# Depthwise convolution by image tiles of 8 x 16 in place of even and odd row shifts, with preparation in pieces and another load of the statistics

## The chip, the cores and the metric

The kernel runs on one Trainium2 chip (trn2), on all 8 of its cores. Each core runs the same program, launched once, with its own order of the images. The metric is device time in microseconds of the slowest core.

## What is computed

The reference takes x of (16, 96, 56, 56) through four blocks. Only the first two are touched by the change:

```python
x = x + _L0_conv_ref(_ln_c(x), ...)   # depthwise 31x31 and 5x5, each with batch norm, summed
t = _to_tokens(x)
t = t + _L0_ffn_ref(_ln_t(t), ...)    # 96 -> 384 -> 96, sign weights, 8-bit clips by groups of the batch
x = _from_tokens(t, x)
x = x + _L1_conv_ref(_ln_c(x), ...)   # attention in 7x7 windows with a bias by relative position
t = _to_tokens(x)
t = t + _L1_ffn_ref(_ln_t(t), ...)    # four experts, two taken for each token
```

`_ln_c` normalizes over the 96 channels at each pixel. `_dw_conv_bn` convolves each channel by itself and normalizes it by mean and variance over all 16 images, so every core convolves all 16 images of all channels and keeps six of them.

## The kernel before

A core goes through stages, each a block of its own with all engines meeting between them: `norm_statistics`, `convolve`, `ffn_first`, `ffn_second`, `ffn_join`, `attention`, `moe_gates`, `moe_experts`.

`norm_statistics` (L135) reads x in 24 chunks of four channels. A chunk is 112 rows of pixels (two image rows of 56 columns, put at partitions 0 and 72 of 128, `PITCH`) by 448 columns (16 images by 28 row pairs). SyncE loads it as two transfers of 56 partitions (L192) in a ring of four buffers, whose padding rows are cleared first (L231, L262). TensorE sums x through an identity product (L249, and from chunk 17 on over a pair that VectorE has added, L252), ScalarE squares (L210), VectorE adds two of the four squares (L303), GpSimd the other two (L241). In between VectorE lays the taps, split in a high and a low half-precision part, into lines (`taps_lines`), makes sums of taps (`taps_sums`), and prepares the weights of the feed-forward and attention stages (`between`, L293). ScalarE stores the lines to memory. The end is mean, variance, root and reciprocal (L309 to L316).

`convolve` (L320) goes over 96 channels in a software pipeline: `staggered` (L14) gives every stage of a channel a lag in steps, and on each engine the stages of one step stand in the order of its list. A matrix of taps (128 x 128, a band) is a window of the line of taps, read with one element of shift a partition, so that loading it is one transfer from memory of 128 rows of 2952 half-precision elements (`load_taps`, L116, two of them, high and low), and a vertical shift is another window. Image rows are taken as even and odd pairs: `qr_bank` takes the even pairs by one set of matrices and the odd ones by another, `p_bank` takes their sum by the sum of taps, and the odd result is p minus q minus r. Each product is made three times (high by high, high by low, low by high, L466 to L468), so TensorE has 96 products a channel: 27 for q, 24 and three for one missing column for r, 15 for the 5 x 5 kernel, 27 for p, and beside them two small ones for the means (L518). SyncE loads x_c in a ring of four (L131), taps in a ring of three (L120, L122), the latter after `conv_done` of three channels before. VectorE normalizes (L564, L568) and makes the low halves (L574, L576); ScalarE the high halves (L528, L530) and the copies out of PSUM (L536, L543); GpSimd adds pairs (L433), q and r (L441, L443), and the result (L449 to L458). VectorE then takes bn_stats (L590, L591), averages over partitions by TensorE, works out variance and gain in short steps and scales into x1 (L627).

`ffn_second` (L924) goes over 42 tiles of 448 tokens. TensorE makes a layer of 384 (L975, L976), ScalarE the Gelu (L1003) into `h` (ring of two), VectorE clips it to a high half (L1024) and makes 924 of 1344 elements of the low half (L1028), GpSimd clips (L1063) and makes the other 420 (L1065). TensorE takes both halves through the second layer (L985, L986), and ScalarE adds the bias.

## Time and profile before

| | us |
|---|---|
| median of the two runs shown | 2097.79 |
| lowest and highest | 2085.84, 2109.74 |
| the profiled execution | 2087.58 |
| its span, slowest core (core 6 of 8) | 2085.9 |
| the fastest core's span | 2053.1 |
| TensorE, weight load, VectorE, ScalarE, GpSimd busy | 1713.5, 1370.0, 1377.9, 859.7, 930.7 |
| statistics | 0 to 126 |
| convolution, first to last product | 138.5 to 1161.7 |
| first feed-forward layer | 1179 to 1280 |
| second | 1280 to 1458 |
| attention | 1470 to 1880 |
| experts | 1880 to 2086 |

The busy times are of the whole span; which engine decides differs from stage to stage, since the stages do not overlap but for loads made ahead. A stage is read by what its waiting engines wait for. The times of the table's lower half are from the span's start.

### The profile page before, as it was taken

The page shows a single profiled execution, that of the slowest core. Times are in us where ns is not written, and L with a number is a line of the kernel's source. Part 1 is how long each engine was busy: PE and PEld are TensorE (multiplying, and loading weights), DVE is VectorE, ACT ScalarE, POOL GpSimd, SP SyncE. Part 2 cuts the span into 40 slices and gives each one's busy share as a digit, 9 for nine tenths or more (in the row PEclk, how much of TensorE's full clock was granted, in tenths as well). Part 3 has the DMA queues.
Part 4 walks back from the last instruction along what each step waited for, and adds up shares of the span by engine and source line. Part 5 has one row for each costly group of instructions (what it writes and reads, how often), then busy time and mean ns, then how long its engine had stood idle before and what let it go on. Part 6 is the DMA issues. An engine that isn't in the chain of part 4 may idle for free. (4 is left out here: it accounts for less than half of the span.)

```text
span 2085.9 us, 43498 instructions; the slowest of 8 cores (2053.1 to 2085.9 us)
## 1 busy us (share of the span) xinstructions
PE 1713.5 (82%) x16602; PEld 1370.0 (66%) x16602; DVE 1377.9 (66%) x3307; ACT 859.7 (41%) x1487; POOL 930.7 (45%) x1178
## 2 busy tenths in 40 slices
PE   6658788988989999989889597666588888589998
PEld 2348787888888888888888453333366666475665
DVE  7953454556755555655546597765699888576887
ACT  2421222222222222222222364544387777457776
POOL 5732333334533443434333584887244444432333
PEclk9889999999999999999999798997699889758999
DMA  8899979999888999999897000000000000002221
GB/s 202 209 219 213 212 188 243 225 229 235 220 218 240 237 241 224 249 234 227 214 220 208 1 1 1 0 0 1 1 2 3 2 2 2 2 2 64 63 59 50
DMA packets 176144, 269.23 MB, mean 129 GB/s; under 512 B 13092, under 2 KB 147752, under 8 KB 175714
## 3 DMA queue, kind: packets, MB, share of 16 engines
q1 hardware_dynamic: 173432, 262.46, 50.6%
q10 hardware_dynamic: 2506, 3.99, 0.8%
q8 instruction: 133, 2.18, 0.4%
q14 instruction: 73, 0.60, 0.1%
HBM read 261.72 MB, written 4.69 MB: 128 GB/s over the span
## 5 line engine op out<-in xcount | busy, mean ns | idle before, releaser
L466 PE MATMUL p_qr_bank<-p_x_hi,taps 128*128 128x208 f16 (+5 forms) x1728 | 440.2, 261 | 17.8 <-DVE p_x_lo L574 17.8
L467 PE MATMUL p_qr_bank<-p_x_lo,taps 128*128 128x208 f16 (+5 forms) x1728 | 445.5, 262 | 0.0
L468 PE MATMUL p_qr_bank<-p_x_hi,taps 128*128 128x208 f16 (+5 forms) x1728 | 439.6, 261 | 0.0
L564 DVE TENSOR_TENSOR p_cent<-x_c,pix_mean 128x448 f32<-128x448 f32 x96 | 68.5, 713 | 325.6 <-DMA x_c<-in_x_pix 325.5
L441 POOL TENSOR_TENSOR p_q_plus_r<-p_qr 128x224 f32<-128x224 f32 x96 | 62.3, 649 | 419.4 <-ACT p_qr L536 419.4
L528 ACT ACTIVATE p_x_hi<-p_norm 128x448 f16<-128x448 f32 x96 | 55.4, 577 | 451.0 <-DVE p_norm L568 449.2
L466 PE MATMUL p_p_bank<-p_s_hi,sum_taps 128*128 128x176 f16 (+4 forms) x864 | 211.5, 247 | 0.0
L467 PE MATMUL p_p_bank<-p_s_lo,sum_taps 128*128 128x176 f16 (+4 forms) x864 | 210.4, 247 | 0.0
L468 PE MATMUL p_p_bank<-p_s_hi,sum_taps 128*128 128x176 f16 (+4 forms) x864 | 209.2, 247 | 0.0
L466 PEld LDWEIGHTS p_qr_bank<-p_x_hi,taps 128*128 128x128 f16 x1728 | 179.5, 104 | 22.7 <-issue 18.5
L1689 POOL TENSOR_TENSOR a_p_lo<-a_p_f,a_p_hi 128x384 f16<-128x384 f32 x128 | 114.3, 913 | 157.2 <-ACT a_p_f L1556 156.5
L468 PEld LDWEIGHTS p_qr_bank<-p_x_hi,taps 128*128 128x128 f16 x1728 | 176.6, 102 | 4.3
L467 PEld LDWEIGHTS p_qr_bank<-p_x_lo,taps 128*128 128x128 f16 x1728 | 175.0, 102 | 4.0
L553 ACT ACTIVATE p_small_part<-p_y_small,p_offset,p_gain 128x168 f32<-128x168 f32 x96 | 50.6, 527 | 283.2 <-DVE p_offset L624 283.2
L433 POOL TENSOR_TENSOR p_pair_sum<-p_norm 128x224 f32<-128x224 f32 x96 | 59.2, 616 | 210.2 <-DVE p_norm L568 210.1
L2140 DVE TENSOR_TENSOR m_h_lo<-m_h,m_h_hi 128x1176 f16<-128x1176 f32 x64 | 129.1, 2017 | 32.3 <-ACT m_h_hi L2130 32.3
L518 PE MATMUL p_means<-p_part,p_average 128*128 128x16 f32 x192 | 37.0, 269 | 120.2 <-DVE p_whole L598 114.8
L2160 POOL TENSOR_TENSOR x<-x,m_y 96x392 f32<-96x392 f32 x64 | 65.8, 1028 | 153.0 <-DVE m_y L2148 153.0
L466 PE MATMUL p_small<-p_x_hi,taps 128*128 128x208 f16 (+2 forms) x480 | 133.5, 278 | 0.0
L468 PE MATMUL p_small<-p_x_hi,taps 128*128 128x208 f16 (+2 forms) x480 | 133.1, 277 | 0.0
L467 PE MATMUL p_small<-p_x_lo,taps 128*128 128x208 f16 (+2 forms) x480 | 133.1, 277 | 0.0
L518 PEld LDWEIGHTS p_means<-p_part,p_average 128*128 128x128 f32 x192 | 31.0, 203 | 132.8 <-issue 132.7
(358 smaller groups left out, 5154.5 us busy)
## 6 DMA issues: line engine op xcount, KB each, us to landing
taps<-lines SPq DMA_DIRECT2D x192, 738.0 KB, 8.7
sum_taps<-sum_lines SPq DMA_DIRECT2D x96, 576.0 KB, 13.2
p_x_in<-in_x_pix SPq DMA_DIRECT2D x48, 392.0 KB
x_c<-in_x_pix SPq DMA_DIRECT2D x192, 98.0 KB
m_gates<-gates SPq DMA_DIRECT2D x16, 588.0 KB, 4.0
x<-in_x_rev SPq DMA_DIRECT2D x12, 672.0 KB, 16.3
out<-x SPq DMA_DIRECT2D x16, 147.0 KB, 3.3
a_index<-in_rel_index ACTq DMA_DIRECT2D x1, 1200.5 KB
```

The lines of the kernel that those rows point to most:

```text
L433: pool.tensor_tensor(by_batch(pair_sum[:, v, :]), pairs[:, 0], pairs[:, 1], ALU.add).then_inc(paired, 1)
L441: pool.tensor_tensor(by_batch(q_plus_r[:, v, :]), q, r[:, :, 1:HALF_ROWS + 1], ALU.add).then_inc(qr_added, 1)
L466: pe.matmul(out, t_hi, hi, start=first, stop=False)
L467: pe.matmul(out, t_hi, lo, start=False, stop=False)
L468: return pe.matmul(out, t_lo, hi, start=False, stop=last)
L518: pe.matmul(means[:, 0:16], average[:], part[:], start=True, stop=True).then_inc(averaged, 1)
L528: act.activation(x_hi[:, v, :], norm[:, v, :], ACT.Copy).then_inc(hi_made, 1)
L553: act.activation(small_part[:, v, :], y_small[:, c % KEPT, 0:SCOLS], ACT.Identity, scale=gain[:, v, 1:2], bias=offset[:, v, :]).then_inc(s ...
L564: dve.tensor_tensor(cent[:], x_c[:, u, :], pix_mean[:], ALU.subtract).then_inc(centred, 1)
L1689: pool.tensor_tensor(p_lo[:, u, bank].rearrange("p h q -> p (h q)"), p_f[:, u, bank], p_hi[:, u, bank].rearrange("p h q -> p (h q)"), ALU. ...
L2140: dve.tensor_tensor(h_lo[:, s % 4], h[:, u], h_hi[:, s % 4], ALU.subtract).then_inc(lo_made[u], 1)
L2160: pool.tensor_tensor(tile_of(T * i + v), tile_of(T * i + v), y[:, u, :], ALU.add).then_inc(added[u], 1)
```

## The change

Statistics. x lies in memory as 24 chunks of 128 rows with the padding already in it, so a row of a chunk is 7168 bytes in one piece. The first four chunks, which fill the ring, are loaded whole (L189); from the fifth on two transfers of 56 rows leave the padding out (L193), and nothing is cleared. All squares are added by VectorE, two channels at a time (L295), and folded at the end; every second chunk has two channels added before the product. Mean and squared mean go to ScalarE (L228, L229), which loads the table of the root ahead (L231). The preparation of weights is cut in pieces that stand after single chunks, and the spreading of attention's heads goes to ScalarE. Two transfers of lines and two of the small kernel's lines are stored; there are no sums of taps.

Convolution. The image is cut in tiles of 8 rows by 16 columns, whose 128 pixels stand on the partitions; a column of the operand is one tile of one image (4 column blocks by 7 row blocks by 16 images, 448). A 31 x 31 kernel then reaches two row blocks and one column block away, so it is fifteen block shifts (L311), each a 128 x 128 matrix. VectorE and ScalarE spread the taps into these matrices (L588, L678) out of a transfer of 128 rows of 1920 elements (L121), which ScalarE issues. The normalized image is moved into tiles by transfers from SBUF to SBUF (L423), and the result of six images back into rows (L410), four column blocks by two parities for each pair of channels. The 5 x 5 kernel works on rows as before (L539). Channels go in pairs through everything but the products.

Second feed-forward stage. `h` has a ring of three. VectorE clips the first third to a high half and the last third in place, ScalarE makes the middle third's high half by a second Gelu (L1113), low halves are made for 896 elements, and the last third goes through the second layer as one full-precision product (L1097). GpSimd has no part.

Attention's biases are placed by SyncE during the convolution. The core of the diff:

```diff
-        for parity in range(2):
-            sp.dma_start(x_in[PITCH * parity:PITCH * parity + HW, n % XRING],
-                         x_pix[n * CH:(n + 1) * CH, HW * parity:HW * (parity + 1), :].rearrange("c p n -> p c n")
-                         ).then_inc(x_loaded[n % XRING], 16)
+        if n < XRING:
+            sp.dma_start(x_in[:, n % XRING], x_pix[n]).then_inc(x_loaded[n % XRING], 16)
+        else:
+            for parity in range(2):
+                rows = slice(PITCH * parity, PITCH * parity + HW)
+                sp.dma_start(x_in[rows, n % XRING], x_pix[n, rows]).then_inc(x_loaded[n % XRING], 16)
...
-        for c in range(SPLIT):
-            before(dve, sq_summed, n * SPLIT + c)
-            dve.tensor_tensor(total_sq[:], total_sq[:], x_sq[:, n % SQRING, c], ALU.add).then_inc(sq_summed, 1)
+        for c in range(0, CH, 2):
+            before(dve, sq_summed, (n * CH + c) // 2)
+            dve.tensor_tensor(total_sq[:], total_sq[:], x_sq[:, n % SQRING, c:c + 2], ALU.add).then_inc(sq_summed, 1)
...
+BLOCK_SHIFTS = [(a, b) for b in (0, -1, 1) for a in (0, -1, 1, -2, 2)]
+PREPARE, MOVE, SPREAD, CONVOLVE, MOMENTS, VARIANCE, FINISH = 0, 1, 3, 4, 5, 6, 7
...
+def large_kernel(c):
+    n, v = c // 2, c % 2
+    pe.wait_ge(hi_spread, c + 1)
+    pe.wait_ge(lo_spread, c + 1)
+    pe.wait_ge(x_moved[n % RING], MOVES * 16 * (n // RING + 1))
+    before(pe, y_copied, c - 1, 2)
...
+    for k, (a, b) in enumerate(BLOCK_SHIFTS):
+        cols = lambda s, t: t[:, max(0, s[1]):CBLOCKS + min(0, s[1]), max(0, s[0]) * B:(RBLOCKS + min(0, s[0])) * B]
+        mm = three_products(cols((-a, -b), out), matrices[:, c % 2, 0, a + 2, b + 1, :], matrices[:, c % 2, 1, a + 2, b + 1, :],
+                            cols((a, b), hi), cols((a, b), lo), k == 0, k == len(BLOCK_SHIFTS) - 1)
...
+staggered(C, [(first_of_pair(halves), PREPARE), (spread_high, SPREAD), (end_of_pair(finish), FINISH), (copy_large, CONVOLVE),
+              (copy_small, CONVOLVE), (load_next_taps, SPREAD), (end_of_pair(deviation), VARIANCE)])
...
+staggered(C, [(first_of_pair(prepare), PREPARE), (moments, MOMENTS), (first_of_pair(low_halves), PREPARE), (spread_low, SPREAD),
+              (end_of_pair(finish), FINISH), (end_of_pair(variance), VARIANCE), (prepare_weights, 0)])
...
-        for m in range(MT):
+        for m in range(HALVED):
...
+        pe.wait_ge(clipped, t + 1)
+        pe.matmul(y2[:, t % 2, 0:TOKENS], w2_last[:], h[:, t % RINGH, HALVED, :], start=False, stop=True).then_inc(through, 1)
```

TensorE, before, where the small kernel of a channel ends and the product with the sums begins (x_hi and x_lo are the halves of the normalized image, 16 x 13 is images by row pairs):

```order
L468 MATMUL p2_small<-p2_x_hi,taps0 128x16x13
L466 MATMUL p2_small<-p2_x_hi,taps0 128x16x14
L467 MATMUL p2_small<-p2_x_lo,taps0 128x16x14
L468 MATMUL p2_small<-p2_x_hi,taps0 128x16x14
L466 MATMUL p2_p_bank<-p2_s_hi,sum_taps0 128x224
L467 MATMUL p2_p_bank<-p2_s_lo,sum_taps0 128x224
L468 MATMUL p2_p_bank<-p2_s_hi,sum_taps0 128x224
```

And now, where the large kernel of a channel ends and its small one begins (3 x 80 is column blocks by row blocks and images):

```order
L514 MATMUL p2_large<-tile_x,p2_matrices 128x3x80
L515 MATMUL p2_large<-tile_x,p2_matrices 128x3x80
L516 MATMUL p2_large<-tile_x,p2_matrices 128x3x80
L514 MATMUL p2_small<-p2_pix_x,small_taps1 128x448
L515 MATMUL p2_small<-p2_pix_x,small_taps1 128x448
L516 MATMUL p2_small<-p2_pix_x,small_taps1 128x448
L514 MATMUL p2_small<-p2_pix_x,small_taps1 128x336
```

The products with sums of taps are gone, the columns of a product are 240 to 448 for the large kernel where they were 160 to 224, and the matrices come from a buffer that other engines write.

ScalarE, before, one channel of the convolution (the high halves of x and of the pair sum, the finish of another channel, the two copies out of PSUM, the root):

```order
L528 ACTIVATE p2_x_hi<-p2_norm 128x448
L530 ACTIVATE p2_s_hi<-p2_pair_sum 128x224
L553 ACTIVATE p2_small_part<-p2_y_small,p2_offset,p2_gain 128x168
L536 ACTIVATE p2_qr<-p2_qr_bank 128x464
L543 ACTIVATE p2_y_small<-p2_small 128x448
L547 ACTIVATE p2_dev<-p2_wvar,p2_eps 128x2
```

And now, one pair of channels:

```order
L575 ACTIVATE p2_pix_x<-p2_norm 128x2x4x112
L588 ACTIVATE p2_matrices<-taps1 128x1920
L642 ACTIVATE p2_small_part<-p2_y_small,p2_offset,p2_gain 128x4x42 x2
L609 ACTIVATE p2_y<-p2_large 128x336
L610 ACTIVATE p2_y<-p2_large,p2_in_tile 128x112
L620 ACTIVATE p2_y_small<-p2_small,p2_in_image 128x448
L121 DMA taps1<-lines 128x1x1920 x2
L588 ACTIVATE p2_matrices<-taps2 128x1920
L609 ACTIVATE p2_y<-p2_large 128x336
L610 ACTIVATE p2_y<-p2_large,p2_in_tile 128x112
L620 ACTIVATE p2_y_small<-p2_small,p2_in_image 128x448
L121 DMA taps2<-lines 128x1x1920 x2
```

The spread of a channel's high taps stands ahead of the copies of the channel before it, and behind each copy out of the small kernel stand two transfers of taps.

SyncE, before, one channel:

```order
L131 DMA x_c<-in_x_pix 56x448 x2
L120 DMA taps0<-lines 128x2952 x2
L122 DMA sum_taps0<-sum_lines 128x9x256
```

And now, one pair of channels:

```order
L410 DMA p2_y_rows<-p2_y 16x8x42 x6
L410 DMA p2_y_rows<-p2_y 8x8x42 x2
L128 DMA small_taps0<-small_lines 128x4x416
L136 DMA x_c<-in_x_pix 128x896
L423 DMA tile_x<-p2_pix_x 64x1x448 x6
L423 DMA tile_x<-p2_pix_x 32x1x448 x2
```

Taps have left SyncE's queue, and sixteen moves inside SBUF have come to it.

## Rows read from the trace of the kernel before

**Rows 1.** Stretches of core 6: busy us of each engine, PEclk, DMA share, GB/s.

```profile
0.00:126.00 126.00, 80.94 (x192) 35.98 (x192) 104.97 (x139) 44.29 (x28) 77.89 (x65) 0.93 0.89 209
400.00:600.00 200.00, 175.78 (x1851) 165.89 (x1848) 120.94 (x383) 47.41 (x110) 84.59 (x132) 0.97 0.95 228
603.00:607.00 4.00, 4.00 (x27) 3.57 (x26) 1.25 (x2) 0.10 (x2) 2.73 (x6) 0.50 0.97 334
614.00:618.00 4.00, 4.00 (x48) 3.96 (x47) 1.38 (x4) 0.97 (x2) 2.99 (x5) 1.00 0.72 224
```

**Rows 2.** Waits: engine, line, for whom, us in total, times, longest.

```profile
DVE p_cent L564 <- DMA x_c<-in_x_pix: 325.5, 81, 15.2
```

**Rows 3.** The DMA view of 400 to 1100 us.

```profile
DMA  9989999899996998899998999889898999897989
...
q1 hardware_dynamic: 107332, 159.67, 91.0%
...
taps<-lines SPq DMA_DIRECT2D x133, 738.0 KB, 8.5
sum_taps<-sum_lines SPq DMA_DIRECT2D x66, 576.0 KB, 12.5
x_c<-in_x_pix SPq DMA_DIRECT2D x134, 98.0 KB
x<-in_x_rev SPq DMA_DIRECT2D x9, 672.0 KB, 16.4
```

**Rows 4.** TensorE in order of time near 602 and 614 us: start, us.

```profile
602.01 0.58 PE L518 MATMUL p_means<-p_part,p_average 128*128 128x16 f32 x2 [4.11 <-DVE p_whole L598]
...
609.66 0.35 PE L466 MATMUL p_small<-p_x_hi,taps 128*128 128x448 f16 x1
609.85 0.35 PE L467 MATMUL p_small<-p_x_lo,taps 128*128 128x448 f16 x1
...
613.85 0.26 PE L466 MATMUL p_qr_bank<-p_x_hi,taps 128*128 128x224 f16 x1
613.95 0.26 PE L467 MATMUL p_qr_bank<-p_x_lo,taps 128*128 128x224 f16 x1
```

**Rows 5.** Products of L466: ns min/median/max, first and last start.

```profile
L466 PE MATMUL p_qr_bank<-p_x_hi,taps x1728: 190/255/405, 138.5 to 1157.4; 128*128 128x224 f16 x192
...
L466 PE MATMUL p_p_bank<-p_s_hi,sum_taps x864: 230/247/261, 147.3 to 1161.5; 128*128 128x176 f16 x39, 128*128 128x208 f16 x38, 128*128 128x160 f16 x38, 128*128 128x192 f16 x38
```

**Rows 6.** Groups by line and form: busy us, mean ns, idle before.

```profile
L564 DVE TENSOR_TENSOR p_cent<-x_c,pix_mean 128x448 f32<-128x448 f32 x96 | 68.5, 713 | 325.6 <-DMA x_c<-in_x_pix 325.5
...
L528 ACT ACTIVATE p_x_hi<-p_norm 128x448 f16<-128x448 f32 x96 | 55.4, 577 | 451.0 <-DVE p_norm L568 449.2 <-PE p_p_bank L468 1.8
...
L303 DVE TENSOR_TENSOR p_total_sq<-p_total_sq,p_x_sq 128x448 f32<-128x448 f32 x48 | 48.8, 1017 | 13.4 <-ACT p_x_sq L210 11.6
...
L210 ACT ACTIVATE p_x_sq<-p_x_in 128x1792 f32<-128x1792 f32 x24 | 40.5, 1696 | 68.7 <-DMA p_x_in<-in_x_pix 35.2 <-DVE p_total_sq L303 32.2 <-POOL p_pool_sq L241 0.8
```

**Rows 7.** SyncE's queue in order of time: start, us of the issues.

```profile
421.53 7.40 SPq L131 DMA_DIRECT2D x_c<-in_x_pix  x2
428.98 1.78 SPq L120 DMA_DIRECT2D taps<-lines  x2
```

**Rows 8.** Tile f_h: ns min/median/max, first and last start.

```profile
L1003 ACT ACTIVATE f_h<-f_y,f_scale x42: 1374/1381/1383, 1283.9 to 1444.7; 128x1344 f32<-128x1344 f32 x42
L1024 DVE TENSOR_SCALAR f_h_hi<-f_h x42: 842/1002/1476, 1285.4 to 1446.2; 128x1344 f16<-128x1344 f32 x42
L1028 DVE SCALAR_TENSOR_TENSOR f_h_lo<-f_h,f_h_hi x42: 1100/1103/1369, 1286.3 to 1447.5; 128x924 f16<-128x924 f32 x42
L1063 POOL TENSOR_SCALAR f_h<-f_h x42: 1247/2580/3352, 1286.4 to 1449.4; 128x420 f32<-128x420 f32 x42
L1065 POOL TENSOR_TENSOR f_h_lo<-f_h,f_h_hi x42: 977/1197/1982, 1289.0 to 1450.7; 128x420 f16<-128x420 f32 x42
```

**Rows 9.** Full-precision products in order of time in the statistics.

```profile
22.66 3.27 PE L249 MATMUL p_total<-p_x_in,ident 128*128 128x448 f32 x8 [1.63 <-DMA p_x_in<-in_x_pix]
```

More of the change, by code:

```diff
@@ L725, in two_before, with take_signs @@
+    def take_signs(dve):
+        dve.wait_ge(signs, 4)
+        dve.wait_ge(compared, 2)
+        dve.tensor_tensor(of_w1(w1_sign), above1[:], below1[:], ALU.subtract).then_inc(signs, 1)
+        dve.wait_ge(compared, 4)
+        dve.tensor_tensor(of_w2(w2_sign), above2[:], below2[:], ALU.subtract).then_inc(signs, 1)
+        dve.wait_ge(signs, 6)
+    return Preparation(load=load, pool=pool_part, tensor=tensor, first=first, second=[means, compare, take_signs])
 def two_before(eng, done, i, u, per_tile):
@@ L956, in parts @@
             if k is None:
[L957 to L963 removed]
+                return y_other[:, t % 2, :], whole[:, 0:TOKENS]
+            return image_tile(y_own, k), bass.AP(whole.tensor, whole.offset + 2 * HW - 1, [list(whole.ap[0]), [2 * HW, TCOLS], [-1, 2 * HW]])
         @block.sync
@@ L1159, in pool_part @@
         pool.memset(table[:], 0.0).then_inc(rows, 1)
-        pool.memset(rel_bias[:], 0.0).then_inc(bias_cleared, 1)
+        for t in (wq, wk, wv):
+            for half in range(2):
+                pool.memset(t[:, half], 0.0).then_inc(cleared, 1)
+        pool.memset(rel_bias[:], 0.0).then_inc(cleared, 1)
     def columns(n):
@@ new lines, in copy, with spread_heads, part @@
+        act.dma_start(bias_dram, bias_halves[:]).then_inc(biases_stored, 16)
+    def spread_heads(half, pieces):
+        src, parts = ((w_hi, BIASED), (w_lo, C))[half]
+        def part(act):
+            act.wait_ge(cleared, 6)
+            act.wait_ge(halved, 3)
+            for t, at in pieces:
+                for rep in range(3):
+                    act.activation(t[0:parts, half].rearrange("p (h r) -> p h r", r=32)[:, :, rep * HD:(rep + 1) * HD],
+                                   src[0:parts, at:at + C].rearrange("p (h d) -> p h d", d=HD), ACT.Copy).then_inc(spread_out, 1)
+            for odd in range(2 if not pieces else 0):
+                act.activation(wv[0:parts, half, odd, :].rearrange("p (h d) -> p h d", d=HD),
+                               src[0:parts, 2 * C:3 * C].rearrange("p (h e d) -> p h e d", e=2, d=HD)[:, :, odd, :],
+                               ACT.Copy).then_inc(spread_out, 1)
+        return part
@@ L1237, in first, with one_hots, part, place_biases @@
         dve.tensor_tensor(table_halves[:, :, 1], table[:], table_halves[:, :, 0], ALU.subtract).then_inc(table_halved, 1)
-    return Preparation(load=load, pool=pool_part, tensor=tensor, first=first, copy=copy, place=place, end=placed_all)
+    def one_hots(k):
+        def part(dve):
+            dve.wait_ge(step, 7)
+            dve.wait_ge(index_cast, 1)
+            dve.tensor_scalar(one_hot[:, k, :], index_f[:], row_f[:, k:k + 1], None, ALU.is_equal).then_inc(hot, 1)
+        return part
+    return Preparation(load=load, pool=pool_part, tensor=tensor, first=[halve, small_tables, one_hots(0), one_hots(1)], copy=copy,
+                       spread_heads=[spread_heads(half, pieces) for half in range(2) for pieces in (((wq, 0),), ((wk, C),), ())], cast_index=cast_index, end=all_made)
+def place_biases(eng, bias_dram, rel_bias, placed, n):
+    half, odd = divmod(n, 2)
+    heads = bass.AP(bias_dram.tensor, bias_dram.offset + (half * HEADS + odd) * WTOK * WTOK,
+                    [[WTOK, WTOK], [2 * WTOK * WTOK, HEADS // 2], [1, WTOK]])
+    to = rel_bias[HALF * half:HALF * half + WTOK, odd * HP * WTOK:(odd + 1) * HP * WTOK]
+    eng.dma_start(to.rearrange("q (h k) -> q h k", k=WTOK), heads).then_inc(placed, 16)
 IN_WORK = 2
```

1015 lines of the change are left out of this document (531 added, 484 removed).

## The prediction

> **What bounds the kernel now.** I read the stretches first, because the kernel is a row of stages that share nothing: the statistics to about 126 us, the convolution from 138 to about 1160, the first feed-forward layer to 1280, the second to 1458, then attention and the experts, whose code the change leaves alone. The DMA share is 0.89 in the statistics and 0.95 in a stretch of the convolution [rows 1]. In the convolution TensorE is busy 176 us of 200, so two candidates are close together. The waits part them: VectorE sits 325.5 us until its input transfer lands, 81 times [rows 2]. The DMA view of 400 to 1100 us says how full the transfers are: queue 1 takes 91.0% of all 16 engines and moves 159.67 MB, with 133 tap issues, that is 66.5 channels in 700 us, or 10.53 us a channel [rows 3]. A channel moves two taps of 738 KB, sum taps of 576 KB, two x_c of 98 KB and an eighth of 672 KB: 2332 KB. Last comes TensorE's own time order: at full clock it goes from one 448-column product to the next in 0.19 us (609.66 to 609.85) and for 224 columns in 0.10 us (613.85 to 613.95) [rows 4]. The channel that follows 4.11 us of idling at 602.01 lasts until the next begins at 613.85. From 603 to 607 us it gets a clock of 0.50 and does 27 products, from 614 to 618 the next gets 1.00 and does 48 [rows 1]: the waits also cost clock, the level of 1.2 in place of 2.4 GHz. With the 0.10 a product for 13 or 14 columns a batch, 0.08 to 0.09 for 11 or 12 and 0.07 for 10, which I read between these rows, the 96 products of a channel want some 8.9 us. The stage takes 10.7 (first product at 138.5 us, last started at 1161.5, over 96) [rows 5]. So it is bound by transfers, with TensorE 17% behind.
>
> **The convolution, transfers.** A channel now needs: two taps of 128 x 1920 x 2 bytes, 960 KB; small taps of 128 x 4 x 416 x 2 bytes a pair, 208 KB a channel; x, padded to 128 rows, 224 KB; the image to tiles, SBUF to SBUF, 112 rows of 3584 bytes a pair, 196 KB; results back to rows, 74 KB; x1, 84 KB. Together 1746 KB against 2332, or 0.75. By bytes 10.7 becomes 8.0 us. Against it: the results go back in pieces of 168 bytes, 896 of them a pair, and no row shows a piece under 512 bytes at work. Lower bound: they cost by their bytes, 8.0 us. Upper bound: each costs like a 512-byte piece, which moves at the mean rate of rows 3 (159.67 MB in 0.91 x 16 x 700 us is 15.7 KB a microsecond and engine, so 33 ns); 448 a channel are 14.6 us of an engine instead of 4.8, over 16 engines 0.6 us, so 8.6.
>
> **The convolution, TensorE.** Products a channel fall from 96 to 60, but they are wider. The fifteen block shifts cover 290 groups of 16 columns, 4640 columns, three times; the small kernel keeps 1312, three times. At 0.19 us per 448 columns (0.1867 if only columns count, 0.0035 above) that is 5.96 + 1.69 us, and 0.15 for the means: 7.8 us, against 8.9. The edge products no longer have an odd inner size. So floor 7.8, transfers 8.0 to 8.6; I take 8.3. 96 x 8.3 = 797 us in place of 1023: **-226 us**, with 749 and 826 us as the near ends (-274, -197).
>
> **The engines that take over work.** ScalarE now spreads the high taps and issues their transfers. Its durations lie on a line through 448 elements in 577 ns and 1792 in 1696 ns [rows 6]: 1920 cost 1.80, 896 cost 0.95, 336 and 112 cost 0.48 and 0.30, 168 cost 0.34. A pair: 2 x 1.80 + 0.95 + 2 x 0.78 + 2 x 0.58 + 2 x 0.34 + 0.2 is 8.2 us, and four issues of taps, of which the queue shows two in 1.78 us [rows 7], 3.6 more: 11.8 of 16.6 us. Behind a late issue stands the high spread of the next channel, and TensorE waits for that one; between the end of a small kernel and that need lie 7.65 us, and copy, issues, halves and spread want 0.58 + 1.8 + 0.95 + 1.8 = 5.1. It fits. VectorE a pair: two full-width operations of 896 (2 x 1.43, twice the 713 ns of rows 6), low halves and four bn_stats at the same price, 1.4 and 2.9, and two scalings and a dozen short steps, for which I estimate 2.2: 9.4 us in all, and two copies of 1920 half-precision elements, for which no row exists. Nearest rows: 1344 elements to half precision in 1002 ns, so 1.4 us each; 448 with two inputs beside GpSimd in 1017 ns, so 4.4 us each [rows 6, 8]. I take 1.4 (one input, no GpSimd sum beside it): 12.2 of 16.6 us. At 4.4 VectorE would need 18.2 us a pair, 9.1 a channel. GpSimd loses its three additions a channel and is far from any limit. SyncE has 18 issues a pair in place of 10, one waiting on the other: eight tile moves, eight row moves, two loads. At 0.9 us each that is 16.2 us, just inside 16.6; but tiles are asked for three channels ahead and x two pairs ahead, so a lag drains. The tail behind the last product I leave as it is.
>
> **The statistics.** Bytes are the same but for padding in the first four chunks (0.46 MB). At 209 GB/s, the stage's rate [rows 1], 19.7 MB are 94 us; pieces grow from 1792 to 7168 bytes, and at the 228 GB/s of the convolution it would be 86: -8, between 0 and -12. Rounds of clearing ahead of the first load go (-2), the GpSimd half of the squares and its fold go, and the Sqrt table is loaded before the variance is there (-2). VectorE takes all squares in 48 wide additions; the old 48 cost 1017 ns each beside GpSimd [rows 6], and twice the 0.71 us of the two-input operation of rows 6 is 1.4, so 68 us for 49: hidden, though with the pieces of preparation it comes near the transfers. The convolution's first product now waits for a pair and for a move to tiles (+2, hardly hidden). Sum **-10 us**, range -25 to +5.
>
> **The second feed-forward stage.** Medians a tile: the Gelu 1381 ns, VectorE's clip 1002, its rest 1103, GpSimd's clip 2580 and difference 1197 [rows 8]. GpSimd alone is 3.8 us a tile of 3.9 (42 tiles in the 161 us from 1283.9 to 1444.7). It goes: VectorE clips two thirds only and takes 896 of the rest (about 0.4 + 0.4 + 1.1 + 0.6 = 2.5), ScalarE adds a 448-wide Gelu (1.4 + 0.6 + 0.6 = 2.6), and TensorE swaps two half-precision products for one in full precision. Four such products took 3.27 us at full clock [rows 9], 0.82 each, so ten at 0.19 and one at 0.82 are 2.7 us. Late next is TensorE. 42 x 2.85 = 120: **-41 us**; if the full-precision product ran at half clock it is 3.5 us a tile and -12.
>
> **Sum.** The profiled execution took 2087.6 us (span 2085.9). 2087.6 - 226 - 10 - 41 = 1810.6; I say **1810 us**. That execution lies low in the runs shown (2085.8 and 2109.7, median 2097.8); I do not add the 10.
>
> **A rule weighed.** Rows 3 show one rate for everything and cannot tell whether engines or memory set it. The Trainium skill, page "DMA: Bandwidth & Descriptors", sections "Where 436 GB/s comes from" and "Why small descriptors are slow (HBM only)", says that the memory side binds loads, while moves from SBUF to SBUF are bound by the fabric and do not suffer from small pieces. By that rule tiles and rows cost nothing here and TensorE is the bound (rival 1); by the even rate they count in full.
>
> **Rivals.**
> 1. TensorE becomes the bound. Only the bytes from memory count, 1476 of 2332 KB, 6.8 us, less than 7.8. Conv 749 us, and the time is 1810 - 48 = 1762. For it: TensorE needs 7.8 and never idles if fed. And 603 to 607 us moved 334 GB/s [rows 1], so the pieces of some transfers go faster than the mean. Against it: 8.0 by bytes, and faster large pieces mean dearer small ones.
> 2. A feeding engine becomes the bound: VectorE at 9.1 us by the dear copy, or ScalarE held by its issues, with 0.4 us of lost clock as in rows 4. Conv 96 x 9.5 = 912: 1925.
> 3. The second stage does not do what it is for: the full-precision product at half clock, and the rest as forecast: 1839.
> 4. Slower: SyncE. A pair passes 18 issues in order. Rows 7 show two x_c issues in 7.40 us while the queue is full. If the mean is 1.35 us, a pair takes 24.3 us and a channel 12.2: conv 1166, +143 - 51, 2180. It decides from 1.24 us an issue (1074 us for conv, which eats the 51 elsewhere). Against it: the full queue follows sum taps of 1152 pieces, which go.
>
> **How the numbers follow.** Forecast 0.42, rival 1 0.24, rival 2 0.22, rival 3 0.07, rival 4 0.05. The range 1715 to 1925 takes in rival 1 with the good ends of the other stages (1762 - 15 - 20) and rival 2 at its price; left out are rival 4, rival 2 beyond it and a few surprises. 2% is about what a measurement of this kernel can tell from no change. Faster by more: all but rival 4 and a bad half of rival 2's tail, 0.92; within 2% 0.03; slower 0.05.
>
> **What would show it.** Right: a channel of 8.3 us, DMA share near 0.9 there, products 0.19 us apart for 448, ScalarE and VectorE each with idle time, no GpSimd wait in the second stage and tiles 2.85 us apart. Wrong: TensorE waiting for the spread on VectorE or ScalarE (rival 2), SyncE's issues back to back (rival 4), or a DMA share under 0.8 with TensorE always busy (rival 1). The forecast is wrong altogether if the time lies outside 1715 to 1925.

## The result, and the profile after

The changed kernel takes 1758.39 us (median; its profiled execution 1763.21 us) against 2088.2 us of the kernel before, which ran beside it. The ratio is 0.841, with an interval of 0.837 to 0.845: 16% faster. The forecast of 1810 us is 2.9% too high. The time lies inside the range of 1715 to 1925 and next to the 1762 us of rival 1. In some executions the cores of one die showed a lower clock and took some per cent longer; the ratios leave these out, the medians don't.

The slowest core of the profile is core 6 again, which lets its spans be compared. They fell from 2085.9 to 1760.7 us, by 325.2. Its stages, each read from the first and last start of an instruction:

| piece of core 6 | before | after | difference | forecast |
|---|---|---|---|---|
| start to first product of the convolution | 138.5 | 116.1 | -22.4 | -10 |
| first to last product of the convolution | 1023.0 | 775.0 | -248 | -226 |
| last product of it to the first Gelu (tail, first layer) | 122.4 | 113.1 | -9.3 | 0 |
| first to last Gelu of the second feed-forward stage | 160.8 | 108.8 | -52 | -41 |
| after the last Gelu | 641.2 | 647.7 | +6.5 | 0 |

The +6.5 us of the last line is scatter of this core: the code there is the same, each core needs 640 to 650 us for it in both kernels, and the median over the eight cores is 645.0 before and 644.9 after.

The stretches of core 6 (length, busy us of TensorE's products and weight loads, VectorE, ScalarE and GpSimd with the number of instructions, granted clock, DMA share, GB/s) answer to [rows 1]:

```profile
0.00:103.00 103.00, 71.97 (x176) 31.81 (x177) 74.69 (x100) 48.71 (x44) 8.05 (x20) 0.98 0.90 242
200.00:400.00 200.00, 181.06 (x1388) 129.79 (x1387) 125.86 (x274) 96.67 (x138) 44.65 (x72) 0.96 1.01 211
400.00:600.00 200.00, 192.56 (x1513) 140.40 (x1512) 138.71 (x289) 102.99 (x148) 46.60 (x73) 0.98 1.04 226
600.00:800.00 200.00, 200.00 (x1587) 146.73 (x1586) 141.66 (x300) 109.55 (x156) 48.90 (x78) 1.00 1.04 234
1010.00:1110.00 100.00, 100.00 (x451) 52.54 (x450) 81.62 (x148) 90.07 (x112) 0.00 (x0) 1.00 0.00 1
```

Two columns matter in the convolution. From 600 to 800 us TensorE is busy for all 200 us at a granted clock of 1.00, and the DMA share is 1.04. Both are full, where before, from 400 to 600 us, the share was 0.95 and TensorE busy for 176 of 200. The statistics move 242 GB/s in place of 209. In the second feed-forward stage (1010 to 1110 us) TensorE never stops.

The waits of the convolution, 116 to 891 us, answer to [rows 2]:

```profile
ACT p_y L609 <- PE p_large L516: 139.1, 52, 3.8
DVE p_part L686 <- PE p_means L566: 87.5, 44, 8.7
...
PE p_small L514 <- DMA small_taps<-small_lines: 26.4, 7, 7.0
...
PE p_small L514 <- DVE p_pix_x L666: 12.1, 1, 12.1
```

VectorE's 325.5 us of waiting for x are gone. VectorE and ScalarE now wait for TensorE. TensorE itself waits for one thing once it has begun: seven times for small taps that land late. The 12.1 us are the wait ahead of its first product.

The DMA view of 200 to 800 us answers to [rows 3]:

```profile
DMA packets 108526, 134.19 MB, mean 224 GB/s; under 512 B 47919, under 2 KB 83646, under 8 KB 108464
...
q10 hardware_dynamic: 21161, 72.23, 54.9%
q1 hardware_dynamic: 87303, 61.15, 47.6%
...
taps<-lines ACTq DMA_DIRECT2D x148, 480.0 KB, 9.6
x_c<-in_x_pix SPq DMA_DIRECT2D x37, 448.0 KB, 10.6
small_taps<-small_lines SPq DMA_DIRECT2D x37, 416.0 KB, 8.5
```

148 tap transfers are 74 channels, so a channel costs 1.81 MB in place of 2.40 (159.67 MB over 66.5 channels), 0.755 of it. The rate is what it was: 224 GB/s against 228 (159.67 MB in 700 us). The two queues, ScalarE's q10 and SyncE's q1, come to 102.5% of all engines.

The groups of the convolution by line and form answer to [rows 6]:

```profile
L588 ACT ACTIVATE p_matrices<-taps 128x1920 f16<-128x1920 f16 x96 | 172.4, 1795 | 39.5 <-issue 37.1 <-DVE p_matrices L678 2.3
...
L678 DVE COPY p_matrices<-taps 128x1920 f16<-128x1920 f16 x96 | 109.5, 1141 | 0.0
```

### The profile page after: what moved, and what is told of

Same layout as the page of the kernel before. It is cut to its first block and busy times, and to the rows that moved or that the text cites. A ratio compares the mean times of both kernels' runs of the same rounds, so it can differ in the third digit from the quotient of the medians.

```text
span 1760.7 us, 35587 instructions; the slowest of 8 cores (1724.1 to 1760.7 us)
## 1 busy us (share of the span) xinstructions
PE 1549.5 (88%) x13036; PEld 1057.6 (60%) x13036; DVE 1290.5 (73%) x2497; ACT 1044.9 (59%) x1545; POOL 499.9 (28%) x665
## 5 line engine op out<-in xcount | busy, mean ns | idle before, releaser
L514 PE MATMUL p_large<-tile_x,p_matrices 128*128 128x240 f16 (+5 forms) x1440 | 424.8, 295 | 0.0
L515 PE MATMUL p_large<-tile_x,p_matrices 128*128 128x240 f16 (+5 forms) x1440 | 424.8, 295 | 0.0
L516 PE MATMUL p_large<-tile_x,p_matrices 128*128 128x240 f16 (+5 forms) x1440 | 424.7, 295 | 0.0
L588 ACT ACTIVATE p_matrices<-taps 128x1920 f16<-128x1920 f16 x96 | 172.4, 1795 | 39.5 <-issue 37.1
L514 PEld LDWEIGHTS p_large<-tile_x,p_matrices 128*128 128x128 f16 x1440 | 145.1, 101 | 48.0 <-issue 0.2
L516 PEld LDWEIGHTS p_large<-tile_x,p_matrices 128*128 128x128 f16 x1440 | 141.0, 98 | 48.5 <-issue 0.2
L515 PEld LDWEIGHTS p_large<-tile_x,p_matrices 128*128 128x128 f16 x1440 | 141.0, 98 | 47.9
L514 PE MATMUL p_small<-p_pix_x,small_taps 128*128 128x336 f16 (+2 forms) x480 | 128.5, 283 | 38.5 <-DMA small_taps<-small_lines 26.4
L686 DVE BATCH_NORM_STATS2 p_part<-p_y 128x6 f32<-128x448 f32 x96 | 60.2, 627 | 133.2 <-PE p_means L566 87.5
L515 PE MATMUL p_small<-p_pix_x,small_taps 128*128 128x336 f16 (+2 forms) x480 | 135.9, 283 | 0.0
L516 PE MATMUL p_small<-p_pix_x,small_taps 128*128 128x336 f16 (+2 forms) x480 | 120.9, 283 | 0.0
L620 ACT ACTIVATE p_y_small<-p_small,p_in_image 128x448 f32<-128x448 f32 x96 | 60.9, 635 | 82.4 <-PE p_small L516 80.9
L678 DVE COPY p_matrices<-taps 128x1920 f16<-128x1920 f16 x96 | 109.5, 1141 | 0.0
L2241 ACT ACTIVATE m_h<-m_y 128x1176 f32<-128x1176 f32 x64 | 73.7, 1151 | 39.9 <-PE m_y L2216 39.8
L688 DVE BATCH_NORM_STATS2 p_part<-p_y_small 128x6 f32<-128x448 f32 x96 | 59.3, 618 | 44.5 <-ACT p_y_small L620 44.5
L666 DVE TENSOR_TENSOR p_pix_x<-p_norm,p_pix_x 128x896 f16<-128x896 f32 x48 | 52.4, 1093 | 53.6 <-ACT p_pix_x L575 53.6
```

Of the source, the lines that this page charges most:

```text
L514: pe.matmul(out, t_hi, hi, start=first, stop=False)
L515: pe.matmul(out, t_hi, lo, start=False, stop=False)
L516: return pe.matmul(out, t_lo, hi, start=False, stop=last)
L588: act.activation(spread_to(c, 0), every_shift(c, 0), ACT.Copy).then_inc(hi_spread, 1)
L620: act.activation(y_small[:, n % SMALL_PAIRS, v, :], small[:, c % 2, 0:COLS], ACT.Identity, scale=in_image[:, 0:1]).then_inc(small_copied, 1)
L678: dve.tensor_copy(spread_to(c, 1), every_shift(c, 1)).then_inc(lo_spread, 1)
```

## The experiments

Twelve runs followed, two of them the changed kernel again. The table gives for each profile the median of the eight cores, with the lowest and highest: the first product of the small kernel, the time from it to the last one (the convolution), and for the second feed-forward stage the time from first to last Gelu. The kernel before, read in the same way, begins at 145.4 us (its first large product, as in the table above, comes some 7 us earlier) and takes 1001.3 (982.7 to 1013.7) and 161.5 us.

| profile | convolution begins | convolution | Gelus | ratio to before |
|---|---|---|---|---|
| after | 115.8 | 762.4 (746.6 to 775.0) | 108.8 | 0.841 [0.837, 0.845] |
| control | 113.7 | 753.6 (748.3 to 765.6) | 108.9 | 0.839 [0.833, 0.846] |
| control_2 | 115.2 | 759.3 (740.6 to 765.9) | 108.9 | 0.848 [0.845, 0.852] |
| ring3 | 113.8 | 760.7 (747.9 to 774.6) | 108.9 | 0.841 [0.837, 0.845] |
| half_taps | 115.2 | 746.2 (740.9 to 749.5) | 108.8 | 0.829 [0.824, 0.834] |
| few_products | 116.8 | 751.4 (743.5 to 763.4) | 108.8 | 0.836 [0.830, 0.841] |
| few_rows | 113.5 | 703.5 (686.3 to 716.4) | 108.8 | none; one fast run, 1704.5 us |
| few_half | 114.6 | 638.6 (627.2 to 649.7) | 108.8 | none; one fast run, 1633.6 us |
| rows_336 | 115.6 | 751.5 (740.6 to 760.9) | 108.8 | 0.837 [0.832, 0.841] |
| stats_whole | 103.8 | 770.0 (755.8 to 778.8) | 108.9 | none; two fast runs, 1749.1 and 1769.5 us |
| combined | 104.3 | 762.5 (754.6 to 775.4) | 108.8 | 0.844 [0.839, 0.848] |
| all_halved | 112.9 | 753.9 (742.1 to 764.8) | 111.3 | 0.847 [0.844, 0.851] |
| pool_back | 116.7 | 754.0 (746.1 to 764.8) | 162.6 | 0.870 [0.867, 0.874] |

The same kernel gives 0.839 on one chip and 0.848 on another. So a difference under 1% between kernels of different chips says nothing, and what follows goes by the stages.

**The standard.** The changed kernel once more, on two further chips (control and control_2):

> The changed kernel once more, as the standard for the others of this chip. 1750 to 1765 us, the convolution 748 us on the best core (first product of the small kernel to the last) and some 775 us on the slowest, where small taps arrive late (26.4 us of TensorE's idle time in the first profile).

> The changed kernel again, as the standard beside combined on one chip: 1745 to 1760 us, first product of the convolution at 112 to 118 us, the convolution 748 to 775 us by core.

The convolution took 748 to 766 us and 741 to 766 us by core. control_2's median of 1762.6 us and its best core lie just outside what was expected. A longer convolution goes with late small taps: core 7 of control waits 4.2 us for them and needs 748.3, core 1 waits 16.3 us and needs 765.6.

**ring3: small taps asked for a pair earlier.**

```
-SMALL_RING = 2
+SMALL_RING = 3
```

> Three buffers of small taps in place of two, so that their load is issued a pair earlier. Theory (TensorE is the bound of the convolution, and what the slowest core loses beyond it is the late small taps): the waits for small taps go, every core needs 748 to 752 us for the convolution, the kernel 1733 to 1745 us. Rival (transfers are the bound on the slow cores, the small taps are only where it shows): the wait moves to taps, x or the tiles, the slowest core still needs 770 to 775 us, the kernel stays at 1750 to 1765.

The rival holds. The waits for small taps are gone, and four cores take 748 to 755 us, near the 748 to 752 of the theory, but the other four take 767 to 775. On core 5, the slowest, these waits stand in their place:

| core 5 of ring3, TensorE waits for | us, times |
|---|---|
| tile_x, a transfer | 15.0, 3 |
| matrices, VectorE's spread | 10.2, 2 |

The convolution takes 760.7 us on the median core, among the 753.6 to 762.4 of the changed kernel's profiles. The small taps are only the place where a full stream of transfers shows first.

**half_taps: fewer bytes.** From the fourth channel on the low part of the large taps isn't loaded, so the products with it use an old one:

```
-    for half in range(2):
+    for half in range(2 if c < RING else 1):
         eng.dma_start(taps[c % RING][:, half, :], ...
```

> From the fourth channel on the low part of the large taps isn't loaded any more (the products use the stale one): 480 KB of 1746 a channel less, and 93 issues of ScalarE's queue less; all products stay. If TensorE is the bound: the best core stays at 748 us for the convolution, the slowest comes down to 750 to 755, as nothing arrives late; the kernel 1733 to 1745 us. If the transfers bind on the best core too, each core falls below 740 us.

As the theory said. All cores now lie between 740.9 and 749.5 us, the kernel takes 1734.7. Core 3, the slowest of this profile, in its stretches:

```profile
200.00:400.00 200.00, 200.00 (x1588) 146.72 (x1586) 141.16 (x312) 109.60 (x156) 49.88 (x78) 1.00 0.72 179
400.00:600.00 200.00, 200.00 (x1588) 146.68 (x1587) 139.55 (x304) 109.56 (x156) 48.88 (x78) 1.00 0.71 170
```

TensorE is busy for every microsecond at full clock, with the transfers at 0.72. 746.2 us over 96 channels are 7.77 us (7.72 to 7.81 by core), which is TensorE's floor.

**few_products: less for TensorE.**

```
-                for k, (a, b) in enumerate(BLOCK_SHIFTS):
+                for k, (a, b) in enumerate(BLOCK_SHIFTS[:9]):
```

> The large kernel multiplies with 9 of its 15 block shifts (27 products in place of 45, 3008 columns of 4640, each three times); all transfers, copies and issues stay. This leaves out a part of the convolution. TensorE's own need falls from 7.8 to 5.7 us a channel. If TensorE is the bound with much room behind it, the convolution falls by 200 us to 550. If the transfers are level with it (1746 KB at 233 GB/s are 7.5 us a channel), it falls to 720 only, -30 to -55 us. If SyncE's queue is level (18 issues in 15.6 us a pair), it is 750 us, and the best core gains nothing.

Two fifths of the large kernel's products less bring nothing: 751.4 us. The freed time turns into one wait. Core 3, stretches and TensorE's waits:

```profile
200.00:400.00 200.00, 146.15 (x1006) 95.91 (x1004) 126.93 (x282) 99.57 (x142) 45.10 (x72) 0.85 1.01 222
400.00:600.00 200.00, 155.10 (x1097) 102.62 (x1096) 136.98 (x294) 104.66 (x151) 46.08 (x72) 0.91 1.00 223
```

```profile
PE p_small L514 <- DMA small_taps<-small_lines: 141.4, 27, 10.6
PE p_large L514 <- DMA tile_x<-p_pix_x: 21.4, 13, 4.9
```

What stands behind TensorE takes 7.83 us a channel (751.4 over 96), at a DMA share of 1.0. The number is the one expected for SyncE's queue, and the queue does issue almost all the time: from 200 to 600 us it waits for 11 us in all. This run alone can't part the queue from the transfers. The next one does: with the same issues on SyncE and fewer bytes the convolution is 113 us shorter. So the transfers are the bound here, and the forecast of -30 to -55 us for level transfers was too large: they are where TensorE is.

**few_half: both cuts.**

> Both cuts together: 9 of 15 block shifts, and from the fourth channel on no low part of the large taps is loaded. TensorE needs 5.7 us a channel, the bytes are 1266 KB (5.4 us at 233 GB/s). With few_products alone the convolution stayed at 745 to 765 us. Theory (the transfers are the second bound, level with TensorE): it falls to 550 to 620 us, the kernel to 1550 to 1620. Rival (SyncE's queue, 18 issues in 15.1 to 15.6 us a pair, is the second bound): those issues are all still there, the convolution stays above 700 us.

638.6 us lies between the two expectations. The transfers are no longer the bound: the share falls to 0.88 and 0.84 (the cut also takes half of ScalarE's issues away). SyncE's queue is. Its order of time on core 6 (start, us of the issues), one pair and the start of the next:

```profile
401.58 5.45 SPq L410 DMA_DIRECT2D p_y_rows<-p_y  x8
407.06 0.47 SPq L128 DMA_DIRECT2D small_taps<-small_lines  x1
407.58 0.50 SPq L136 DMA_DIRECT2D x_c<-in_x_pix  x1
408.19 6.71 SPq L423 DMA_DIRECT2D tile_x<-p_pix_x  x8
414.94 0.44 SPq L444 DMA_DIRECT2D x<-in_x_rev  x1
415.47 5.84 SPq L410 DMA_DIRECT2D p_y_rows<-p_y  x8
```

There is no gap, and a pair takes 13.9 us; the one after it takes 13.1. That is 6.6 to 6.9 us a channel, and 638.6 over 96 is 6.65. In few_products, with the stream full, three pairs in a row took 13.1, 17.1 and 15.7 us. So the queue is a third bound, 14% under the other two. Here an issue takes 0.44 to 0.84 us (6.71 us for eight).

**few_rows: fewer small pieces.** 9 block shifts, and one block of columns in four goes back to rows:

```
-            for j in range(CBLOCKS):
+            for j in range(1):
```

> 9 of 15 block shifts, and of the results only one block of columns in four goes back to rows: 2 of 8 issues a pair and 256 of 896 pieces of 168 bytes, 108 KB a pair of 3492 less (3%). If SyncE's queue is the second bound (12 issues in place of 18), the convolution falls from some 750 us to 560 to 650. If the bytes are, it falls by 3%, to 725 to 740. If the small pieces are dear by the piece (33 ns each on one of 16 engines is 1.3 us a pair for 640), it falls by some 60 us, to 690.

The convolution falls by 48 us, to 703.5. That is more than the 3% of the bytes (23 us), less than a bound by the queue would give, and the queue now has waits of its own: on core 0 39.9 us for ScalarE's copy and 22.2 for VectorE's low halves, of 400. The transfers are full still:

```profile
200.00:400.00 200.00, 158.66 (x1118) 105.08 (x1118) 143.21 (x315) 109.31 (x158) 50.29 (x79) 0.91 1.05 235
```

48 us over 48 pairs are 1.0 us a pair, 16 us of one engine for 640 pieces of 168 bytes: 25 ns each. At the mean rate of rows 3 (15.7 KB a microsecond and engine) their bytes are 11 ns. So these pieces cost about double their bytes, and moves from SBUF to SBUF take their part of a full stream. In part the gain may be the six issues. The queue's own figures speak for the pieces. From 200 to 700 us, in the mean of eight cores, SyncE's queue takes 124.9 us of one engine a pair in few_products and 110.7 in few_rows (share of the queue in the DMA view, times 16 engines, over pairs counted by the taps moved): 22 ns for each of the 640 pieces.

**rows_336: the same bytes in half as many pieces.** The own images of both channels of a pair stand side by side, the first channel's in reverse:

```
-                    rows = bass.AP(..., [[2 * per, cols * TR // 2], [COLS, 2], [1, SLOT_RUN]])
+                    rows = bass.AP(..., [[2 * per, cols * TR // 2], [1, 2 * SLOT_RUN]])
...
+            at, step = (BROW - 1, -1) if v == 0 else (BROW, 1)
```

> ScalarE writes the large kernel's results so that the own images of both channels of a pair stand side by side (the first channel's in reverse), and the moves back to rows then have 448 pieces of 336 bytes a pair in place of 896 of 168. Bytes, issues and products stay. few_rows took away 640 pieces and 108 KB a pair and the transfer-bound convolution fell by 48 us (median core, 751 to 703), 1.0 us a pair, 16 us of one engine over 640 pieces: 25 ns each, where its bytes alone are 11 ns. If the price is by the piece, 448 fewer pieces are worth up to 0.45 us a pair of transfers (0.2 us a channel), the late small taps become rare, every core needs 746 to 755 us for the convolution, and the kernel 1735 to 1748 us. If the price is by bytes (and few_rows gained by its six fewer issues), nothing changes: median core 754 to 762, slowest some 770, 1745 to 1765 us.

751.5 us on the median core, against 753.6, 759.3 and 762.4 in the three profiles of the changed kernel, and the lowest ratio of a kernel that computes everything, 0.837. On the same chip pool_back, whose convolution is that of the changed kernel, takes 754.0. The direction is that of a price by the piece, but control has 0.839 with overlapping intervals: a shorter time isn't shown, and TensorE's floor of 746 leaves little room for one. The price itself does show. SyncE's queue takes 113.2 us of one engine a pair, where the six profiles with the pieces of the changed kernel (after, control, control_2, all_halved, pool_back, ring3) have 118.7 to 120.2. That is 6 us for 448 pieces fewer at the same bytes, some 14 ns each. It is an estimate, since the packets' time depends on the rest of the stream too: half_taps has 110.7 with all its pieces.

**stats_whole: the last part of the change undone.** Every chunk of the statistics in one transfer of 128 rows:

```
-                if n < XRING:
-                    sp.dma_start(x_in[:, n % XRING], x_pix[n])...
-                else:
-                    for parity in range(2):
-                        ...
+                sp.dma_start(x_in[:, n % XRING], x_pix[n])...
```

> The statistics load every chunk in one transfer of 128 rows, with the 16 padding rows (the first four chunks do so anyway): 20 x 16 rows of 7168 bytes, 2.29 MB more of 19.7. If the transfers set the pace there (DMA share 0.90), the stage gets 9 to 10 us longer (2.29 MB at 242 GB/s) and the convolution starts at 124 to 127 us; if VectorE's squares do (48 of 1.09 us, 75 us busy of 103), it is 0 to 3 us. The rest is unchanged: 1750 to 1765 us.

Both expectations missed, and by the sign. The convolution begins at 103.8 us in place of 112.9 (all_halved, of the same chip): the padding rows make the stage 9 us shorter, not 10 longer. The DMA view of the first 86 us of core 0, of stats_whole, and below it of all_halved:

```profile
DMA packets 5001, 24.85 MB, mean 289 GB/s; under 512 B 1049, under 2 KB 1565, under 8 KB 4870
```

```profile
DMA packets 4748, 21.61 MB, mean 251 GB/s; under 512 B 1246, under 2 KB 1762, under 8 KB 4617
```

Two transfers of 56 rows move fewer bytes a second than one of 128. In the first 20 us, with the chunks that both kernels load whole, the rates are alike (236 and 230 GB/s); from 50 to 86 us they are 287 and 246. Why isn't shown. An uneven spread of 56 rows over 16 engines doesn't explain it by itself: with at most 4 rows of each transfer, 8 of both, an engine has no more to do than with the 8 rows of a whole chunk. But the earlier start is given back: the convolution takes 770.0 us. On core 0 the third pair's x lands late (VectorE), and TensorE's tiles behind it:

```profile
116.58 1.09 DVE L652 TENSOR_TENSOR p_cent<-x_c,pix_mean 128x896 f32<-128x896 f32 x1 [6.10 <-DMA x_c<-in_x_pix]
```

```profile
PE p_small L509 <- DMA small_taps<-small_lines: 13.6, 3, 7.3
...
PE p_large L509 <- DMA tile_x<-p_pix_x: 9.8, 1, 9.8
```

The spans agree: median core 1741.7 us, against 1740.8 of all_halved, whose second feed-forward stage is 2.5 us longer. So loading the chunks in two parts neither helps nor harms the kernel's time as far as this shows.

**combined: three edits that might add up.** The edits of stats_whole and rows_336 together, and a third place for pairs of x:

```
-PLACES = 2
+PLACES = 3
```

> Three edits in the changed kernel: every chunk of the statistics in one transfer of 128 rows, the moves back to rows in pieces of 336 bytes, and three places for pairs of x in place of two, so that the third pair, which TensorE's tiles waited 9.8 us for in stats_whole, is asked for earlier. Theory (three loads near one level, so that a gain at the start lasts only where the transfers in the convolution have room): the convolution begins at 103 to 106 us and takes 745 to 755 us on every core, the kernel 1722 to 1738 us, 1% under control_2. Rival (the stream of transfers is full from the first load on, so that an earlier start is given back whole, as in stats_whole): it begins at 104 but takes 760 to 770, the kernel 1740 to 1755, no different from control_2 and rows_336.

The rival holds. The convolution begins at 104.3 us and takes 762.5, so that it ends at 867 us (median start and length added), at the low end of the 867 to 878 us of the six profiles whose transfers are those of the changed kernel; stats_whole ends at 874. On core 0:

```profile
PE p_large L521 <- DMA tile_x<-p_pix_x: 14.9, 1, 14.9
```

The one wait at the start has grown from 9.8 to 14.9 us; the third place didn't shorten it. The ratio is 0.844 against 0.848 for control_2 beside it, with overlapping intervals: no difference is shown. None of these runs that computes everything beats the changed kernel beyond the scatter.

**all_halved and pool_back: the second feed-forward stage.** First without the full-precision product, GpSimd still out:

```
-    HALVED = MT - 1
+    HALVED = MT
...
-                pe.matmul(y2[:, t % 2, 0:TOKENS], w2_last[:], h[:, t % RINGH, HALVED, :], ...
```

> In the second feed-forward stage all three thirds go as two half-precision products (12 products of 0.19 us a tile), as before the change, but without GpSimd: VectorE clips and splits 1344 elements, the second Gelu and the full-precision product go. By the rows of before VectorE then needs 1.0 + 1.5 + 0.6 = 3.1 us a tile, TensorE 2.3. Theory (what the stage gained is GpSimd's leaving, the full-precision product only balances): 42 tiles in 125 to 135 us, against 111. Rival (the full-precision product costs as much as it saves, TensorE is the bound at 2.65 us): 97 to 111 us, the kernel up to 14 us faster.

111.3 us, at the edge of the rival's range and far from the 125 to 135 of the theory. Core 0, 1000 to 1080 us:

```profile
L1131 DVE SCALAR_TENSOR_TENSOR f_h_lo<-f_h,f_h_hi 128x1344 f16<-128x1344 f32 x29 | 45.0, 1550 | 0.0
...
L1127 DVE TENSOR_SCALAR f_h_hi<-f_h 128x1344 f16<-128x1344 f32 x29 | 24.8, 856 | 1.6 <-ACT f_h L1109 1.5
```

VectorE is the bound, as the theory had it (busy for all 70 us from 1010 to 1080), but at 2.7 us a tile and not 3.1. The clip costs 0.86 us and not 1.0 once GpSimd is out, and each operation starts some 0.08 us before the recorded end of the one ahead of it. The product in full precision buys 2.5 us in all. Then GpSimd's part as well:

```
+            for t in range(FTILES):
+                pool.wait_ge(hi_made, t + 1)
+                pool.tensor_scalar(own(h, t % RINGH), own(h, t % RINGH), QMAX, None, ALU.min)...
+                pool.wait_ge(pool_clipped, t + 1)
+                pool.tensor_tensor(own(h_lo, t % RINGH), own(h, t % RINGH), own(h_hi, t % RINGH), ALU.subtract)...
```

> The second feed-forward stage works as before the change in the part that splits h: GpSimd clips and splits its 10 of 32, VectorE the rest, all thirds in two half-precision products, one Gelu. Only this stage changes. all_halved (the same without GpSimd) took 111.3 us for its 41 tile steps against 108.9. Theory (the stage was bound by GpSimd's share, and its leaving is the gain): 155 to 161 us, the kernel 46 to 52 us above the changed one, 1795 to 1810. Rival (much of the gain is in the simpler passage through the bias, one instruction for a tile in place of up to two): 130 to 145 us.

162.6 us, and 1811.45 us for the kernel, both just above the theory's range: the whole gain of this stage is gone, with all the rest of the change in place. Core 3, 1000 to 1080 us and below it 1010 to 1080:

```profile
L1168 POOL TENSOR_SCALAR f_h<-f_h 128x420 f32<-128x420 f32 x20 | 42.1, 2106 | 30.5 <-DVE f_h_hi L1132 30.5
L1170 POOL TENSOR_TENSOR f_h_lo<-f_h,f_h_hi 128x420 f16<-128x420 f32 x20 | 29.3, 1467 | 1.7
```

```profile
1010.00:1080.00 70.00, 50.60 (x201) 25.65 (x200) 46.07 (x54) 32.82 (x34) 61.57 (x34) 0.80 0.00 1
```

GpSimd sets the pace, with 3.6 of some 4.0 us a tile and 61.6 of the 70 us busy; the remaining 8.3 us of these 70 it waits for VectorE's high half.

## Why the prediction came out as it did

**What bounds the kernel before.** Read rightly as far as the runs can tell: bytes a channel fell to 0.755 at an unchanged rate, and the convolution to 0.758 (775.0 of 1023.0). No experiment was made on the kernel before itself.

**The convolution, transfers: the step that failed, by size.** I took 8.3 us a channel: 8.0 by bytes, and 0.3 for small pieces, half of their upper bound. Measured were 7.94 on the median core (762.4 over 96) and 8.07 on core 6. The 8.0 was too high already: it scaled the stage's mean of 10.7 us, which holds its start and its gaps, where the 10.53 of rows 3 gives 7.95. The 0.3 above it for small pieces didn't come, although they are dear (25 ns by few_rows, close to the 33 of the upper bound). Before, 0.91 of the engines moved 228 GB/s, now 1.02 of them move 224, 12% less for each unit of share. That isn't the small pieces alone: q10, which carries the taps in rows of 3840 bytes and none of the small pieces, moves 13.7 KB a microsecond and engine (72.23 MB in 0.549 x 16 x 600 us), q1 with all of them 13.4, and rows 3 had 15.7 for everything. The stream had room for the loss, since the share rose from 0.91 to 1.02. I had taken the share of before for a ceiling. What lets it rise wasn't tried.

**The convolution, TensorE.** 7.8 us forecast, 7.77 measured by half_taps. The best cores of the changed kernel run at it (746.6 us on core 2, 7.78 us a channel).

**Rival 1** gave nearly the right time with the wrong reason. It had TensorE as the bound because moves inside SBUF cost nothing. TensorE is the bound on the best cores, but the DMA share is 1.04, not under 0.8 as that rival asked, and few_products with few_half shows the transfers at the same level. So it is a tie of TensorE (7.77) and transfers (7.83), with SyncE's queue at 6.65.

**The rule weighed.** 108 KB in 640 pieces fewer, all moves inside SBUF, shortened a transfer-bound convolution by 1.0 us a pair, twice their share by bytes. The six issues that went with them leave a remainder of doubt, which the 14 ns a piece of rows_336 make smaller. The Trainium skill, page "DMA: Bandwidth & Descriptors", sections "Where 436 GB/s comes from" and "Why small descriptors are slow (HBM only)", has such moves bound by the fabric and not by the memory, and free of the penalty for small pieces. In this full stream that isn't borne out.

**The engines that take over work.** ScalarE's spread 1.80 forecast, 1.795 measured; VectorE's copy of 1920 values 1.4 forecast, 1.14 measured, far from the 4.4 of rival 2. Both engines have time left (103 and 139 us busy of 200). SyncE: 16.2 us a pair forecast, 13.1 to 13.9 when nothing hinders it. Rivals 2 and 4 have nothing for them.

**The statistics: mis-sized, and a wait left out.** -10 forecast, -22.4 measured. 18 of it is the loading: the last square starts at 99.9 us and no longer at 118.1. I priced it with the convolution's 228 GB/s; it ran at 242. The rate of one stage was no bound for another with pieces of 7168 bytes, as the 289 GB/s of stats_whole show again. The sum also took VectorE as hidden and the 209 GB/s of before as the transfers' own rate. But [rows 6] have ScalarE's squares wait 32.2 us for VectorE's sums of squares, and SyncE loads a buffer of x again only when TensorE and ScalarE are done with it. The longest of these waits came while VectorE made the sums of taps (L286 to L290, until 88.2 us), and TensorE waited for VectorE's pair sum behind them. The two waits of the kernel before, and the stretch in which they end:

```profile
90.23 1.70 ACT L210 ACTIVATE p_x_sq<-p_x_in 128x1792 f32<-128x1792 f32 x1 [9.93 <-DVE p_total_sq L303]
...
99.69 1.86 PE L252 MATMUL p_total<-p_x_pair,ident 128*128 128x448 f32 x2 [12.51 <-DVE p_x_pair L299]
```

```profile
97.00:106.00 9.00, 6.26 (x12) 2.84 (x12) 8.93 (x7) 5.51 (x5) 7.45 (x7) 0.68 0.55 123
```

And the squares of the changed kernel:

```profile
L212 ACT ACTIVATE p_x_sq<-p_x_in 128x1792 f32<-128x1792 f32 x24 | 40.7, 1696 | 45.5 <-DMA p_x_in<-in_x_pix 43.6 <-DVE p_total_sq L295 1.9
```

For 9 us the DMA share was 0.55, at 123 GB/s: the loads themselves had been held up. Now the squares wait 1.9 us for VectorE in all and follow the loads. Nor were the bytes the same: ScalarE's queue moved 3.99 MB in the stage before and 2.98 now, chiefly since the lines of sums went. How the 18 us divide between rate, waits and bytes wasn't tried.

**The second feed-forward stage: right in kind, mis-sized.** 2.85 us a tile forecast, 2.65 measured (108.8 over 41). TensorE in order of time:

```profile
1052.23 0.35 PE L1095 MATMUL f_y<-f_h_lo,w_sign 128*96 128x448 f16 x1
1052.41 0.92 PE L1097 MATMUL f_y<-f_h,f_w_last 128*96 128x448 f32 x2
1053.17 0.35 PE L1086 MATMUL f_y<-t_hi,w_sign 98*128 98x448 f16 x1
...
1054.89 0.35 PE L1095 MATMUL f_y<-f_h_lo,w_sign 128*96 128x448 f16 x1
1055.08 0.91 PE L1097 MATMUL f_y<-f_h,f_w_last 128*96 128x448 f32 x2
```

The full-precision product (one, recorded as two) takes 0.76 us to the next start, not 0.82, and the ten others 1.91. The 0.15 us that I had added on top for waiting didn't exist. Rival 3 falls: the clock stays at 1.00. pool_back and all_halved show that GpSimd's leaving is worth 51 us and the product 2.5.

**The tail, left at nothing.** From the last product to the start of the first feed-forward layer 9.5 us pass in place of 17.7. The last pair is handled by its own rules now; which of them gives the 8 us wasn't tried.

**The sum.** 277 us forecast and 325.2 measured on core 6, 48.2 apart. Of these 22 lie in the convolution, 12.4 in the statistics, 11 in the second stage and 9.3 in tail and first layer, less the 6.5 by which this core was slower behind the last Gelu. All four terms erred to the same side, so the 2.9% isn't owed to errors that cancel.

## What to carry to other kernels

Before trusting "bytes down by a quarter, time down by a quarter", work out the floor of the next engine and of each queue as well: here three lay within 15%, and two within 1%, so that taking work from one of them alone brought 1% or nothing. A late transfer that a wait names is not always the one to move: when the DMA share is 1.0, an earlier request only moves the wait to the next transfer. And an engine that has a small share of a tile's work, as GpSimd here had 10 of 32, can set the pace of all.

## What the hardware showed that I had not expected

- The same 224 to 228 GB/s stood at a DMA share of 0.91 before and of 1.02 after, and the share read up to 1.05: a share of 0.91 in a stage that waits for transfers isn't its ceiling.
- One transfer of 128 rows of 7168 bytes passes faster than two of 56 rows: 289 against 251 GB/s in the first 86 us, and a stage 9 us shorter with 2.3 MB more. The cause isn't shown.
- Work of VectorE that stands between two chunks can hold the transfers: after its sums of taps the DMA share fell to 0.55 for 9 us in a stage that reads 0.89 in the mean.
- VectorE's clip of 1344 values to half precision took 0.86 us without GpSimd work beside it, against 1.0 before, and 1.06 in pool_back.
